# A two-layer interaction network: layer 0 in split fp32r matmuls, and its far pairs once for two strips

## The diff under test

From strip 2 on, each of the four tiles of products is split: ScalarE writes `z_hi` (fp32r), VectorE writes `z_lo = z - z_hi`, two tiles at a time, and TensorE runs three fp32r matmuls a tile in place of one fp32 matmul. The weights are split once. Strips 0 and 1 keep the fp32 matmul. The pairs of shift 16 are 16 distinct ones a strip (each was held twice before); two strips share one product of 96 rows, one high part and one low part, and each strip has its own weights for the shared tile. Their fields are loaded into `x_far` by six DMAs every second strip, in place of four every strip. The slots of layer 0 move from 7, 8, 10, 11 to 10, 11, 12, 13, and the far matmul from 13 to 14. VectorE's order in a step changes. The first store of x has two strips in place of one.

```diff
-TILE_SLOTS = (7, 8, 10, 11)
-FAR_SLOT = 13
+TILE_SLOTS = (10, 11, 12, 13)
+FAR_SLOT = 14
+Z_HIGH_SLOTS = (5, 9)
...
+            def z_high(a, piece):
+                act.wait_ge(z_ready, PIECES * a + piece + 1)
+                act.wait_ge(l0_done, a)
+                nc.scalar.copy(z_hi[:, near[piece]], z[:, near[piece]]).then_inc(z_hi_ready, 1)
+
+            def far_high(g):
+
+                if g >= 1:
+                    act.wait_ge(l0_done, 2 * g)
+                act.wait_ge(z_far_ready, g + 1)
+                nc.scalar.copy(far[:], z_far[:]).then_inc(far_hi_ready, 1)
...
-                    if slot == FAR_HIGH_SLOT and a + 2 < STRIPS:
-                        far_high(a + 2)
+                    if slot in Z_HIGH_SLOTS and PLAIN <= a + 2 < STRIPS:
+                        z_high(a + 2, Z_HIGH_SLOTS.index(slot))
+                    if slot == FAR_HIGH_SLOT and a + 2 < STRIPS and a % 2 == 0:
+                        far_high((a + 2) // 2)
...
+            def z_low(a, piece):
+                dve.wait_ge(z_hi_ready, PIECES * (a - PLAIN) + piece + 1)
+                if a > PLAIN:
+                    dve.wait_ge(l0_done, a)
+                nc.vector.tensor_tensor(z_lo[:, near[piece]], z[:, near[piece]], z_hi[:, near[piece]],
+                                        ALU.subtract).then_inc(z_lo_ready, 1)
+
+            def far_product(g):
+                dve.wait_ge(far_in[g % 2], (g // 2 + 1) * FAR_DMAS * DMA)
+                if g >= 1:
+                    dve.wait_ge(far_ready, g)
+                nc.vector.tensor_tensor(z_far[:], x_far[:, g % 2, 0], x_far[:, g % 2, 1],
+                                        ALU.mult).then_inc(z_far_ready, 1)
...
-                        if m < PIECES:
-                            product(a + 2, m)
-                        if m == 4:
-                            far_low(a + 2)
-                        if m == 6:
+                        if m in (0, 2):
+                            product(a + 2, m // 2)
+                        if m == 1 and a % 2 == 0:
+                            far_product((a + 2) // 2)
+                        if m in (3, 4) and a + 2 >= PLAIN:
+                            z_low(a + 2, m - 3)
+                        if m == 5 and a % 2 == 0:
+                            far_low((a + 2) // 2)
+                        if m == 7:
                             take_cur0(a + 2)
                             add(acc0, acc0_done, a + 2, ps0[:])
...
-                nc.tensor.matmul(ps0[:], w0[:, t, :], z[:, 1 + t, :], start=(t == 0), stop=False)
+                if a < PLAIN:
+                    pe.wait_ge(z_ready, PIECES * a + t // 2 + 1)
+                    nc.tensor.matmul(ps0[:], w0[:, t, :], z[:, t, :], start=(t == 0), stop=False)
+                else:
+                    pe.wait_ge(z_lo_ready, PIECES * (a - PLAIN) + t // 2 + 1)
+                    nc.tensor.matmul(ps0[:], w0_lo[:, t, :], z_hi[:, t, :], start=(t == 0), stop=False)
+                    nc.tensor.matmul(ps0[:], w0_hi[:, t, :], z_hi[:, t, :], start=False, stop=False)
+                    nc.tensor.matmul(ps0[:], w0_hi[:, t, :], z_lo[:, t, :], start=False, stop=False)
 
             def layer1_far(a):
-                pe.wait_ge(far_ready, a + 1)
-                nc.tensor.matmul(ps0[:], w0_far[:], far[:], start=False, stop=True).then_inc(l0_done, 1)
+                pe.wait_ge(far_ready, a // 2 + 1)
+                nc.tensor.matmul(ps0[:], w0_far[:, a % 2, :], far[:], start=False, stop=True).then_inc(l0_done, 1)
```

More of the change, by code:

```diff
@@ L51 @@
 ST = 4
-FAR = 0
+FAR_ROWS = 96
+PLAIN = 2
 QUAD = 4
@@ L58 @@
 VEC_BANKS = 4
-PIECES = 3
+PIECES = 2
 W1_PARTS = 4
@@ L76, in build_cin_tower @@
 def build_cin_tower(nc: bass.Bass, dense_t, ids, bases, table, w_top1, b_top1, w_top2, b_top2, w_top3,
-                    w0_wide, w0_tall, w1, identity, same_row, out):
+                    w0_wide, w0_tall, far_wide, far_tall, w1, identity, same_row, out):
     TILES = ids.shape[1]
@@ L107, in build_cin_tower @@
         w0a, w0b = sb("w0a", [P, ST, MAPS]), sb("w0b", [P, ST, MAPS])
-        w0_far_raw = sb("w0_far_raw", [3 * FIELDS, MAPS])
+        far_a, far_b = sb("far_a", [FAR_ROWS, 2, MAPS]), sb("far_b", [FAR_ROWS, 2, MAPS])
         w0 = sb("w0", [P, ST, MAPS])
-        w0_far = sb("w0_far", [3 * FIELDS, MAPS], F32R)
+        w0_hi = sb("w0_hi", [P, ST, MAPS], F32R)
+        w0_lo = sb("w0_lo", [P, ST, MAPS], F32R)
+        w0_far_raw = sb("w0_far_raw", [FAR_ROWS, 2, MAPS])
+        w0_far = sb("w0_far", [FAR_ROWS, 2, MAPS], F32R)
         w1_hi = sb("w1_hi", [P, FIELDS * MAPS], F32R)
         w1_lo = sb("w1_lo", [P, FIELDS * MAPS], F32R)
-        x_shift = sb("x_shift", [P, 2, 1 + ST, COLS])
+        x_shift = sb("x_shift", [P, 2, ST, COLS])
         x_four = sb("x_four", [P, 2, COLS])
-        z = sb("z", [P, 1 + ST, COLS])
-        far = sb("far", [3 * FIELDS, COLS], F32R)
+        x_far = sb("x_far", [FAR_ROWS, 2, 2, COLS])
+        z = sb("z", [P, ST, COLS])
+        z_hi = sb("z_hi", [P, ST, COLS], F32R)
+        z_lo = sb("z_lo", [P, ST, COLS], F32R)
+        z_far = sb("z_far", [FAR_ROWS, COLS])
+        far = sb("far", [FAR_ROWS, COLS], F32R)
         cur0_hi = sb("cur0_hi", [P, CUR, COLS], F32R)
@@ L134, in build_cin_tower @@
         bt2 = sb("bt2", [P, M2])
-        h1 = sb("h1", [P, M1, B])
-        h2 = sb("h2", [P, M2, B])
         y_sb = sb("y_sb", [1, B])
@@ L144, in build_cin_tower @@
         w1_raw = scaled[:, 1].rearrange("p q b n -> p (q b n)")
-        far_whole = z[0:3 * FIELDS, FAR, :]
+        spare = scaled[:, 0].rearrange("p q b n -> p (q b) n")
+        h1, h2 = spare[:, 0:M1, 0:B], spare[:, M1:M1 + M2, 0:B]
         last_bank = (UNITS - 1) % VEC_BANKS
@@ L163, in build_cin_tower @@
         w0_high = sem("w0_high")
+        w0_low = sem("w0_low")
+        far_summed = sem("far_summed")
         w1_high = sem("w1_high")
@@ L173, in build_cin_tower @@
         shift_in = [sem(f"shift_in{s}") for s in range(2)]
+        far_in = [sem(f"far_in{s}") for s in range(2)]
         z_ready = sem("z_ready")
+        z_hi_ready = sem("z_hi_ready")
+        z_lo_ready = sem("z_lo_ready")
+        z_far_ready = sem("z_far_ready")
         far_hi_ready = sem("far_hi_ready")
@@ L194, in build_cin_tower @@
         y_stored = sem("y_stored")
-        W0_DMAS = 2 * SHIFTS // ST + 1
+        W0_DMAS = 2 * SHIFTS // ST + 2
         TOP_DMAS = 7
         FOUR_DMAS = SHIFTS // ST
-        SHIFT_DMAS = 2 * SHIFTS // ST
+        SHIFT_DMAS = SHIFTS // ST
+        FAR_DMAS = FAR_ROWS // SHIFTS
+        FIRST = 2
         STORE_DMAS = FOLD + 1
         PART = FIELDS * MAPS // W1_PARTS
+        near = [slice(0, ST // 2), slice(ST // 2, ST)]
         def place(unit):
@@ L220, in turn_bank @@
         def turn_bank(first, last):
-            return act_sums[:, 0] if (first, last) == (0, 1) else ps0[:]
+            return act_sums[:, 0] if (first, last) == (0, FIRST) else ps0[:]
         block = ctx.enter_context(nc.Block())
@@ L276, in load_shift @@
                 t, s = a // PER_TILE, a % 2
-                if a == 0:
+                if a < FIRST:
                     sp.wait_ge(first_stored, STORE_DMAS * DMA)
@@ L287, in load_shift @@
                                  ).then_inc(four_in[s], DMA)
-                    sp.dma_start(x_shift[rows, s, 1:].rearrange("p t c -> p (t c)"),
+                    sp.dma_start(x_shift[rows, s].rearrange("p t c -> p (t c)"),
                                  bass.AP(at.tensor, at.offset + ST * sq * COLS,
@@ L291, in load_shift, with load_far @@
                                  ).then_inc(shift_in[s], DMA)
[L292 to L296, removed]
+                if s == 0:
+                    load_far(a // 2)
+            def load_far(g):
+                if g >= 2:
+                    sp.wait_ge(z_far_ready, g - 1)
+                for copy in range(FAR_ROWS // (2 * SHIFTS)):
+                    for k in range(2):
+                        at = x_rows[2 * g + k, 0:1, :]
+                        row = (2 * copy + k) * SHIFTS
+                        sp.dma_start(x_far[row:row + SHIFTS, g % 2],
+                                     bass.AP(at.tensor, at.offset,
+                                             [[COLS, SHIFTS], [SHIFTS * COLS, 2], [1, COLS]]),
+                                     ).then_inc(far_in[g % 2], DMA)
             sp.dma_start(ids_raw[:], ids).then_inc(ids_in, DMA)
@@ L310, in _ @@
                     ).then_inc(w0_in, DMA)
-            sp.dma_start(w0_far_raw[:], bass.AP(w0_wide.tensor, SHIFTS * MAPS,
-                                                [[0, 3], [(2 * FIELDS + 1) * MAPS, FIELDS], [1, MAPS]]),
-                         ).then_inc(w0_in, DMA)
+            sp.dma_start(far_a[:], far_wide).then_inc(w0_in, DMA)
+            sp.dma_start(far_b[:], far_tall).then_inc(w0_in, DMA)
             w1_v = w1.rearrange("o (h m) n -> (o m) h n", m=MAPS)
@@ L327, in _ @@
             sp.wait_ge(x_copied, 1)
-            store_x(0, 0, 1, first_stored)
```

(73 more changed lines are left out.)

## What the kernel has to compute

```python
for W in filters:                       # filter_0: 32*32 x 128, filter_1: 32*128 x 128
    z = jnp.einsum('bhd,bmd->bhmd', x0, prev)
    z = z.reshape(b, h * m, d)
    cur = jnp.einsum('bpd,pn->bnd', z, W[0])
    cur = jax.nn.relu(cur)
    prev = cur
    outs.append(cur)
z = jnp.sum(jnp.concatenate(outs, axis=1), axis=-1)
h = jnp.concatenate([z, dense_ctx], axis=1)
h = jnp.maximum(h @ W_top1 + b_top1, 0.0)
h = jnp.maximum(h @ W_top2 + b_top2, 0.0)
y = h @ W_top3
```

## The kernel as it stood

| | before |
|---|---|
| median of three, us | 904.13 (902.3 to 904.83) |
| the profiled execution, us | 903.62 |
| its span, us | 901.8 |
| PE / PEld busy | 852.0 (94%) / 645.2 (72%) |
| DVE / ACT / POOL busy | 751.7 (83%) / 658.4 (73%) / 723.6 (80%) |
| the chain that ended last, by engine | PE 92%, POOL 2%, DMA 2% |
| granted TensorE clock | 0.998 |
| PE waiting for the gathers, for the first `z` | 27.8 us once, 15.3 us in two waits |
| PE waiting for VectorE's chain, for ScalarE's scaling | 0.4 us, 1.1 us |
| DVE product of the far tile (128x512) x32, mean | 679 ns |
| DVE low part of the far tile (32x512) x32, mean | 1011 ns |
| ACT high part of the far tile (96x512) x23 from 200 to 800 us, mean | 621 ns |

### Profiler output for the unedited kernel

The page is one execution under the profiler, slowest core; times in us unless marked ns, Lnnn a source line. Parts: engine busy times, 40 slices in busy tenths (PEclk is TensorE's granted clock), DMA queues, the critical chain, the costliest instruction groups (busy, mean ns, idle before and its releaser), DMA issues.

```text
span 901.8 us, 13313 instructions
## 1 busy us (share of the span) xinstructions
PE 852.0 (94%) x3452; PEld 645.2 (72%) x3452; DVE 751.7 (83%) x2296; ACT 658.4 (73%) x2199; POOL 723.6 (80%) x452
## 2 busy tenths in 40 slices
PE   0189999999999999999999999999999999999998
PEld 0047777777777777777777777777777777777863
DVE  2128999888998999888998989888999889889882
ACT  2167888777877787777777878777887778777832
POOL 6749988888888888888889888888887767787750
PEclk9999999999999999999999999999999999999999
DMA  7590342307330253306420163306411063300000
GB/s 185 119 195 4 80 107 49 73 4 160 73 74 4 55 108 73 74 3 142 92 65 12 33 130 73 74 4 129 103 46 30 19 140 71 72 0 1 1 1 0
DMA packets 42866, 60.43 MB, mean 67 GB/s; under 512 B 22564, under 2 KB 30084, under 8 KB 38693
## 3 DMA queue, kind: packets, MB, share of 16 engines
q1 hardware_dynamic: 38693, 57.47, 28.5%
q0 software_dynamic: 4096, 2.11, 1.7%
HBM read 56.39 MB, written 3.15 MB: 66 GB/s over the span
## 4 chain that ended last, share of the span: by engine, by line
PE 92%; POOL 2%; DMA 2%; SPq 1%; issue 1%; DVE 1%; ACT 1%
PE vec_sums L617 13%; PE vec_sums L618 13%; PE vec_sums L619 13%; PE act_sums L619 13%; PE act_sums L617 13%; PE act_sums L618 13%; PE ps L607 12%; POOL emb L230 2%; PE ps L611 1%; PE vec_sums L703 1%; DMA x_rows<-xt 1%; DMA x_shift<-x_rows 1%; DVE cur L535 1%; SPq L288 0%; PE ps L600 0%
## 5 line engine op out<-in xcount | busy, mean ns | idle before, releaser
L390 ACT ACTIVATE scaled<-act_sums,xs 128x128 f32<-128x128 f32 x2048 | 585.1, 370 | 173.2 <-PE act_sums L619 172.6
L535 DVE SCALAR_TENSOR_TENSOR cur<-vec_sums,xs,cur 128x128 f32<-128x128 f32 x1920 | 523.4, 344 | 36.6 <-PE vec_sums L619 35.2
L242 POOL TENSOR_TENSOR scaled<-scaled 128x1024 f32<-128x1024 f32 x192 | 460.9, 2400 | 103.2 <-ACT scaled L390 97.8
L617 PE MATMUL vec_sums<-w_lo,cur_hi 128*128 128x512 f32 x512 | 250.8, 490 | 0.4 <-DVE cur L535 0.4
L617 PE MATMUL act_sums<-w_lo,cur_hi 128*128 128x512 f32 x512 | 201.9, 394 | 2.7 <-DVE cur_lo L491 1.5
L618 PE MATMUL vec_sums<-w_hi,cur_hi 128*128 128x512 f32 x512 | 200.2, 391 | 0.0
L619 PE MATMUL vec_sums<-w_hi,cur_lo 128*128 128x512 f32 x512 | 200.1, 391 | 0.0
L619 PE MATMUL act_sums<-w_hi,cur_lo 128*128 128x512 f32 x512 | 200.0, 391 | 0.0
L618 PE MATMUL act_sums<-w_hi,cur_hi 128*128 128x512 f32 x512 | 199.7, 390 | 0.0
L230 POOL DMA_INDIRECT emb<-table,ids_sb x128 | 124.8, 975 | 34.6 <-issue 25.3
L607 PE MATMUL ps<-z,w 128*128 128x512 f32 x256 | 133.6, 605 | 15.3 <-DVE z L464 15.3
(11 more groups left out here) (62 smaller groups left out, 276.6 us busy)
## 6 DMA issues: line engine op xcount, KB each, us to landing
x_shift<-x_rows SPq DMA_DIRECT2D x128, 256.0 KB, 4.8
x_four<-x_rows SPq DMA_DIRECT2D x128, 64.0 KB, 3.8
x_shift<-x_rows SPq DMA_DIRECT2D x128, 64.0 KB, 4.8
x_rows<-xt SPq DMA_DIRECT2D x21, 128.0 KB
emb<-table,ids_sb POOLq DMA_INDIRECT x128, 2.7
scaled<-w SPq DMA_DIRECT2D x4, 512.0 KB, 7.0
wt<-W_top SPq DMA_DIRECT2D x2, 512.0 KB, 5.4
x_rows<-xt SPq DMA_DIRECT2D x3, 96.0 KB
```

Source lines behind the costliest of these rows:

```text
L242: nc.gpsimd.tensor_tensor(total, total, halves[:, n], ALU.add).then_inc(part_added, 1)
L390: last = nc.scalar.activation(scaled[:, p % 2, q, e % 2, i * MAPS:(i + 1) * MAPS], act_sums[:, j % ACT_BANKS, i * MAPS:(i + 1) * MAPS], AC ...
L535: nc.vector.scalar_tensor_tensor(out=cur1[:, c % 2, e, :], in0=vec_sums[:, unit % VEC_BANKS, i * MAPS:(i + 1) * MAPS], scalar=factor(c, QU ...
L617: nc.tensor.matmul(bank, hi, w1_lo[:, maps], start=True, stop=False)
```

## Timing with the edit

New time over old: 1.0161, so slower.

The changed kernel took 918.11 us (916.27 to 918.54) against 904.48 us for the kernel before: a ratio of 1.0161, 95% interval 1.0148 to 1.0173. It is slower, where it was forecast faster.

A forecast was written before the change was run, and what follows sets the result against it. TensorE was taken to bound the kernel in every strip. From 904 us, 23 us of saved matmul time came off and 9 us of new TensorE waits were added: 890 us, range 881 to 903.

The forecast's parts named there:

- The saving on TensorE: Layer-0 matmuls on TensorE: three fp32r in place of one fp32 save 0.19 us a tile, 0.78 a strip, 23 us.
- new waits: TensorE waiting for `z_lo` or for a bank, some 0.3 us a strip, 9 us in all.
- The cost of a low part: VectorE's two 128x1024 low parts a strip: 1.2 to 1.5 us each, 2.4 to 3.0 a strip.
- VectorE's room: VectorE's idle time: 2.9 us a strip, 2.1 after TensorE's gain, against 1.6 to 2.2 of net added work.
- The way to the other side: VectorE and GpSimd slow each other on SBUF: low part 1.8 us, strip 26.4 us, time 912 us; chance of slower 0.13.
- run 912: Not a run's number: the whole kernel's time in us, forecast if VectorE and GpSimd slow each other; chance of slower 0.13.
- The far tile: VectorE's work on the far tile, shared by two strips: gives back about 0.8 us a strip in all.

## Review

### Why the prediction was wrong

The forecast was 890 us (881 to 903), faster with a chance of 0.78. The measured time is 918.1 us against 904.5.

**The main cause.** The new low parts (`z_lo = z - z_hi`, 128x1024, both operands in SBUF) and GpSimd's adds (128x1024, 2.4 us) don't run at the same time: one waits for the other to end. Each of the 60 low parts ended 1.08 or 1.09 us behind the end of an add, wherever in the add it had been issued. A low part took 2.05 us in the mean, up to 3.84, and TensorE stood still for 24.7 us in 23 waits for it, some 30 us when the starts of its matmuls are compared with their usual distance of 0.23 us (28.4 us at those stops, some 2 at the restarts). With the low part reading one operand from PSUM, its size and count kept (one copy of ScalarE's moved for it), the kernel took 886.4 us; with GpSimd's adds cut to a sixteenth instead it took 884.4 us; the low part took 1.21 us in both. The same cut in the kernel before changed nothing (903.0 us). So the meeting of the two engines costs 32 to 34 us, and the rest of the change brings 16 to 18.

**The saving on TensorE: right in kind, a third less in size.** The forecast was 0.19 us a tile and 0.78 us a strip, 23 us, less 9 us of new waits. The time from strip to strip went from 25.69 us before the change to 25.15 us with the low part from PSUM, 0.54 a strip and 16 us in 30 strips. What lacks to 0.78 is mostly TensorE waiting for ScalarE's scaling: some 6.4 us of lengthened starts in 29 strips, 0.22 a strip. The new `z_hi` copies (1.06 us each) stand shortly ahead of these places; that they are the reason is argued from that, no run leaves them out. The net gain forecast was 14 us; without the meeting it is 16 to 18.

**The cost of a low part: the step that failed.** The prediction took 1.2 to 1.5 us each, by rows where 512 columns took 0.88 us with two SBUF operands and 0.69 with one in PSUM. It read a mean over 24 instructions as a rate, and so took a wait for a fixed price of the operands. The trace of the kernel before could have told the two apart. Its setup has the very instruction, two SBUF operands included, before GpSimd's first add:

```profile
L579 DVE TENSOR_TENSOR w_lo<-scaled,w_hi 128x1024 fp32r<-128x1024 f32 x4 | 4.9, 1225 | 3.9 <-ACT w_hi L434 3.9
```

So the price alone was 1.22 us. The surplus of 0.19 us for 512 columns was not spread evenly: between 200 and 800 us the fastest of these adds to `acc` took 0.698 and the slowest 1.027. The far tile's low part (32x512), with two SBUF operands as well, had a mean of 1.01 us where 0.68 is what it took alone, and one of them, issued 0.04 us after a GpSimd add, took 2.89 (VectorE, then GpSimd, before the change):

```profile
85.88 2.89 DVE L485 SCALAR_TENSOR_TENSOR far<-z,far 32x512 fp32r<-32x512 f32 x1
```

```profile
83.30 7.75 POOL L242 TENSOR_TENSOR scaled<-scaled 128x1024 f32<-128x1024 f32 x3
```

Every slow pass of these two kinds ended 0.54 or 0.55 us behind the end of a GpSimd instruction. Such a spread is the mark of a wait that depends on when an instruction comes. Its size is set by the other engine's instruction: up to 2.6 us for a low part, where the forecast allowed 0.3. With GpSimd's adds cut to a sixteenth in the kernel before, the far tile's low part fell to 0.68 us each time.

**VectorE's room: wrong because of that.** The forecast left VectorE 2.1 us of idle time a strip for 1.6 to 2.2 of added work, nearly full but just enough. Two of its readings are off. Its 2.9 us of idle time came from waits of the whole span, start included; from 106 to 663 us VectorE was idle for 52.8 us, 2.4 a strip. And its 26.1 us a strip came from counting 23 strips in 600 us, where the starts show 25.69. The conclusion still holds without the meeting: with the low part from PSUM, VectorE keeps up and TensorE has no wait for `z_lo`. With the meeting each strip's two low parts cost 4.1 us and not 2.4, 50 us over the run (123.2 us busy against 72.7 from PSUM). The bound then passes from TensorE to VectorE for most of the run: 98% busy, and 26.48 us a strip up to 676 us, where GpSimd's last gather is.

**The way to the other side was the right one, with too small a chance.** It said: VectorE and GpSimd slow each other, a low part costs 1.8 us, a strip 26.4 us, the run 912 us. Measured were 2.05 us, 26.48 us (25.25 behind the last gather) and 918 us. The mechanism was right. That the figures came so close is luck in part: 26.4 makes 912 only from 26.1 a strip, and from the true 25.69 it makes some 925; what brings the measured time back is the faster last stretch, which nobody forecast. All of slower was given 0.13, though the trace of the kernel before showed the two-operand passes as uneven. The Trainium skill, "SBUF — State Buffer", section "Summary: rules for kernel authors", says that when a VectorE instruction has two SBUF inputs and a GpSimd instruction reads SBUF, the one that is issued second is fully blocked until the first has finished. The traces agree for single adds that were issued first (a low part issued 0.10 us after a 2.41 us add ended 1.09 us behind it). In two points the measurement goes another way, and it decides. Five low parts were issued 0.02 to 0.35 us before the add, while a gather still ran, and waited nonetheless. And with each add done as two halves without a wait between them, a low part issued in the first was blocked to the end of the second, and the longest waited 2.6 us, for both.

**The far tile and the new order: neutral in sum.** With the split alone taken out, the kernel took 904.1 us, against 902.8 for the kernel before beside it (ratio 1.0008, 0.9998 to 1.0017).

### What to carry to other kernels

Before a VectorE pass with two SBUF operands is put beside a busy GpSimd, look at the spread of the passes of that kind which are already there, not at their mean: from 0.70 to 1.03 us for equal instructions says that each can wait, and the wait can reach the length of the other engine's instruction. Then look where the slow ones end: here always at the same distance behind the end of a GpSimd instruction. Keep one operand in PSUM (1.20 to 1.23 us here, without exception). To place the pass where the other engine waits anyway is the other way; no run here tried it. And on an engine with little idle time left, such waits reach the kernel's time; with idle time they needn't: with the split taken out, the far tile's low part took 1.77 us in the mean, and the kernel was no slower.

### What the runs showed of the hardware beyond what was expected

- The exclusion works both ways: a GpSimd sum of 128x256, 0.74 us elsewhere, took 1.80 us when a low part had started 0.01 us before it.
- Cutting GpSimd's add in two halves without a wait between them doesn't open a gap for VectorE: low parts took 2.49 and 3.82 us against 1.21 alone, and the kernel took 927.5 us (how much of that is from the waits stays open).
- The recorded start doesn't say who gets in first: beside the tail of a gather, low parts issued up to 0.35 us before a GpSimd add waited it out (3.51 to 3.84 us).
- The cost hangs on phase: in one and the same run of the changed kernel a strip takes 26.48 us up to the last gather at 676 us and 25.25 us after it, with the same low parts and adds, but the low parts issued later in the adds (1.14 to 2.11 us into them).
